# Attention on one core: a slot's projection chunks side by side, and the third and fourth tile's transposes and value products merged

**Profile.** One profiled execution on the slowest core, in us unless ns is written; L12 is line 12 of the kernel. 1 busy time (PEld: TensorE's weight loads), 2 busy tenths in 40 slices (PEclk: granted clock), 3 DMA queues, 4 the chain that ended last, 5 costly groups with the idle time before them and its releaser, 6 DMA issues. The chain is left out here.

```text
span 3822.7 us, 62170 instructions
## 1 busy us (share of the span) xinstructions
PE 3656.3 (96%) x21540; PEld 3000.5 (78%) x21540; DVE 2513.4 (66%) x5812; ACT 2551.3 (67%) x5267; POOL 2240.1 (59%) x2321
## 2 busy tenths in 40 slices
PE   7999995999999999988999999999999996999998
PEld 5888874878888787876888888888888885788886
DVE  7888874888878888764444444444444443788886
ACT  6888884888888888873444444444444442788887
POOL 7777765787877778742333333333333333777775
PEclk9999997999999999998999999999999998999999
DMA  2111112001001010002000000000000001111111
GB/s 65 59 59 51 47 36 74 23 26 34 26 21 34 26 34 20 23 7 90 9 20 21 20 26 25 28 20 20 20 20 20 20 12 51 44 42 57 59 51 34
DMA packets 143253, 131.52 MB, mean 34 GB/s; under 512 B 6257, under 2 KB 141553, under 8 KB 142961
## 3 DMA queue, kind: packets, MB, share of 16 engines
q1 hardware_dynamic: 142960, 127.56, 10.5%
HBM read 93.99 MB, written 33.55 MB: 33 GB/s over the span
## 5 line engine op out<-in xcount | busy, mean ns | idle before, releaser
L415 POOL TENSOR_SCALAR L_probs<-L_probs,L_row_recip 128x512 f32<-128x512 f32 x1024 | 699.4, 699 | 316.3 <-DVE L_row_recip L662 310.6
L1288 POOL TENSOR_TENSOR L_a<-L_a_full,L_a 128x512 fp32r<-128x512 f32 x256 | 335.7, 1311 | 817.8 <-ACT L_a_full L1337 817.6
L521 ACT ACTIVATE L_probs<-L_probs,L_row_shift 128x512 f32<-128x512 f32 x1024 | 737.9, 721 | 78.6 <-DVE L_row_shift L653 77.6
L669 DVE TENSOR_TENSOR L_pT<-L_pT_ps,L_pT 128x512 fp32r<-128x512 f32 x1024 | 700.5, 685 | 83.6 <-ACT L_pT L531 70.4
L531 ACT ACTIVATE L_pT<-L_pT_ps 128x512 fp32r<-128x512 f32 x1024 | 609.2, 596 | 159.9 <-PE L_pT_ps L851 153.9
L868 PE MATMUL L_oT_ps<-L_pT,L_v_sb 128*128 128x512 f32 x2048 | 669.5, 429 | 11.3 <-ACT L_oT_part L506 11.3
L653 DVE CUSTOM_DVE_ANT_0 L_probs<-L_scores_ps,L_mask 128x512 f32<-128x512 f32 x1024 | 651.3, 686 | 1.8
L1335 ACT ACTIVATE L_a<-L_a_full 128x512 fp32r<-128x512 f32 x256 | 161.9, 632 | 665.5 <-DVE L_a_full L1451 665.3
L851 PE MATMUL L_pT_ps<-L_ident,L_probs 128*128 128x128 f32 x4096 | 588.7, 276 | 10.8 <-POOL L_probs L415 10.8
L851 PEld LDWEIGHTS L_pT_ps<-L_ident,L_probs 128*128 128x128 f32 x4096 | 468.7, 141 | 145.4 <-issue 67.4
L831 PE MATMUL L_scores_ps<-L_kT,L_qT 64*128 64x512 f32 x3072 | 439.3, 412 | 22.8 <-DVE L_hT_full L597 9.4
(11 more groups left out here) (148 smaller groups left out, 5918.7 us busy)
## 6 DMA issues: line engine op xcount, KB each, us to landing
L_x_sb<-x SPq DMA_DIRECT2D x64, 512.0 KB, 4.1
L_res<-x SPq DMA_DIRECT2D x64, 512.0 KB, 3.9
x<-L_res SPq DMA_DIRECT2D x48, 512.0 KB, 2.9
L_adj_sb<-adj SPq DMA_DIRECT2D x48, 256.0 KB, 4.9
out<-L_res SPq DMA_DIRECT2D x16, 512.0 KB, 2.9
L_adj_sb<-adj_t SPq DMA_DIRECT2D x16, 256.0 KB, 4.3
L_probs<-L_qkv SPq DMA_DIRECT2D x2, 768.0 KB, 6.8
L_probs<-L_qkv SPq DMA_DIRECT2D x1, 1536.0 KB, 9.0
```

Source lines behind the costliest of these rows:

```text
L415: nc.gpsimd.tensor_scalar(part, part, row_recip[:, h % 4, q:q + 1], 1.0, ALU.mult, ALU.mult,).then_inc(probs_ready, 1)
L521: nc.scalar.activation(part, part, ACT.Exp, bias=row_shift[:, h % 4, q:q + 1], scale=-1.0, accum_out=row_sum[:, h % 4, q:q + 1],).then_inc ...
L669: nc.vector.tensor_tensor(pT[LO][:, i % RING], pT_ps[:, i % BANKS], exact(pT[HI][:, i % RING]), ALU.subtract).then_inc(pT_lo, 1)
L1288: nc.gpsimd.tensor_tensor(a_sb[LO][:, t], a_full[:, t], exact(a_sb[HI][:, t]), ALU.subtract).then_inc(tanh_lo, 1)
```

**Starting point.**

- time, median of 3 runs: 3823.24 us (3821.82 to 3823.71)
- the profiled execution: its own time, its span: 3824.38 us, 3822.7 us
- TensorE busy, mean granted clock: 3656.3 us (96%), 0.979
- VectorE, ScalarE, GpSimd busy: 66%, 67%, 59%
- high copy of a tile on ScalarE (L531): 596 ns mean, x1024
- low copy of a tile on VectorE (L669): 685 ns mean, x1024
- TensorE, transposes (L851) and value products (L868): 588.7 us in 4096, 669.5 us in 2048

**Task.**

```python
def attention(h, adj, Wq, Wk, Wv, Wo, bo):
    q, k, v = split_heads(h @ Wq), split_heads(h @ Wk), split_heads(h @ Wv)
    sim = einsum('bhid,bhjd->bhij', q, k) * HEAD ** -0.5
    attn = softmax(where(adj[:, None], sim, -finfo.max))
    return einsum('bhij,bhjd->bhid', attn, v) @ Wo + bo

# each layer n
h = maximum(layernorm(x), 0.0)
x = x + layer_n(h, adj)
```

**Change tried.** Three engines' orders inside an attention slot are changed alike. TensorE does the slot's last chunks (v, or x0 and x1) right behind its first (k or q); then it transposes the third and fourth tile, then does the value products of the third and fourth tile. ScalarE and VectorE copy the third tile behind the last chunks, before the fourth. On VectorE the second reciprocal and the norm's steps 2 and 3 change places. No instruction is added or removed.

```diff
@@ ScalarE, slot(h)
                     next_exps(2)
                     chunk("k", 0)
                     chunk("q", 1)
-                    pT_first(h, 2)
                     next_exps(3)
                     chunk("v", 0)
                     chunk("x0", 1)
                     chunk("x1", 1)
+                    pT_first(h, 2)
                     pT_first(h, 3)
@@ VectorE, slot(h)
                     norm_steps(j, a, 0, 1)
                     chunk("k", 0)
                     chunk("q", 1)
-                    pT_rest(h, 2)
+                    norm_steps(j, a, 2, 3)
                     if exists(j + 1):
                         recip(j + 1, a, 1)
-                    norm_steps(j, a, 2, 3)
                     chunk("v", 0)
                     chunk("x0", 1)
                     chunk("x1", 1)
                     norm_steps(j, a, 4)
+                    pT_rest(h, 2)
                     pT_rest(h, 3)
@@ TensorE, slot(h)
                     times_values(h - 1, 1)
                     chunk("k", 0)
                     chunk("q", 1)
-                    transpose(h, 2)
-                    times_values(h - 1, 2)
                     chunk("v", 0)
                     chunk("x0", 1)
                     chunk("x1", 1)
+                    transpose(h, 2)
                     transpose(h, 3)
+                    times_values(h - 1, 2)
                     times_values(h - 1, 3)
```

**Estimate beforehand.** TensorE, 96% busy, was taken to bound the attention layers. From 3823.2 us, +10 for the order of blocks and -15 for saved waits gave about 3818 us, range 3801 to 3836.

**Effect.** The edit saved 0.8% of the run time.

The changed kernel takes 3791.53 us, median of 4 runs (3789.53 to 3796.5), beside 3822.86 us before: a ratio of 0.992, with a 95% interval of 0.9903 to 0.9937. It is 31.3 us faster.

The account below looks back on a forecast made before the run.

Parts of the forecast that it names:

- The order of TensorE's blocks: TensorE's attention slots: one merged pair takes 1.86 us against 1.82 for two separate pairs, 0.04 us in all 256 slots, +10 us.
- The waits: Next scores' waits for VectorE to read the last chunk's bank, 9.4 us in 15 and 5.3 in 28, should go: -15 us.
- No new waits for the tiles' banks: Third tile's copies start later, but transposes reusing their bank come after value products, next scores and four transposes: no new waits.
- The way to slower: Tiles' copies queue at slot's end, VectorE reaches masks late, TensorE held 0.1 us per slot; with order's 10 us, +36 us.

**Why the prediction was wrong.**

The forecast was 3818 us with a range down to 3801; 3791.5 came, beside 3822.9 before. The sum's direction was right, though a gain of over 0.2% had been given no more chance than a time within 0.2% (0.37 each). The gain that came was six times the 5 us forecast.

The main cause of the outcome lies in the 43 of 256 slots (one head of a batch each) whose last projection chunks are the transposed input h (h slots). TensorE's next scores have to wait until VectorE has read that chunk, and VectorE reads it behind ScalarE's copy. ScalarE now comes to the chunk 0.5 us sooner (6.22 instead of 6.74 us after the slot's start), since the third tile's copy, 0.48 us, no longer stands ahead of it. So the reading ends 0.54 instead of 1.02 us after these scores begin (in layer 1 1.04 instead of 1.44). They take 1.62 instead of 2.06 us in 28 slots and 2.10 instead of 2.48 in 15 (means): 17.9 of the 30.0 us by which the attention layers got shorter. With the new order in just these 43 slots the kernel took 3806.9 us, 16.8 less than before; with it in all the others 3818.0 us, 5.8 less.

- **The order of TensorE's blocks, +10 us.** Of the forecast's two terms this one failed most. It set two separate pairs of a tile's transposes and value products at 1.82 us and one merged pair at 1.86, and charged the 0.04 us in every slot. Both were priced by blocks with other neighbours. In the kernel before, the value products ahead of the next scores take 0.64 us and not the 0.55 of those ahead of a chunk, so the two separate pairs come to 1.905 us (means of 119 slots). The merged pair stands behind a chunk and ahead of scores, and takes 0.79 + 1.11, 1.901 us. With the chunks first and nothing merged, the same work took 1.90 us also. The blocks cost the same merged or not.
- **The waits, -15 us.** Right in place, too small, and for half a reason. The list of waits gave 14.7 us. But it counts idle time from the modelled end of the matmul before: a wait listed as 0.19 us lengthened the scores by 0.47, and by the starts of blocks these scores lost 26.6 us. What was saved is 17.9 us, and 8.7 are still lost. The forecast's reason was 0.9 us more TensorE work between chunk and scores, by which layer 1's wait should have vanished as well. The end of the reading moved by 0.48 us only, and by 0.40 in layer 1, as it goes by ScalarE's turn: with TensorE's h chunk put back behind the merged transposes, so that 0.8 us less lay between, the scores took 1.71 us, and not the 2.06 of before. That both copying engines take the chunk before the tile was the half that was right. It needs TensorE's half: with ScalarE's and VectorE's orders changed and TensorE's kept, the kernel was 18.9 us slower than before, and with TensorE's order alone changed 162 us slower.
- **What the sum left out.** The h slots themselves, the slots with output-projection chunks (y slots) in layers 0 and 3, and the ends of the layers got shorter by 3.8, 3.4 and 4.9 us in the two timelines, 12 us with no term in the forecast. Of the h slots' gain 2.9 us is in their own first scores. The ends come to 78.5 to 81.4 us in the five profiled kernels in which TensorE does the chunks first outside the h slots, and to 83.4 to 86.0 in the three in which it doesn't; by which wait is not shown. Why the y chunk's matmuls follow one another faster (0.1136 instead of 0.1178 us each) is open.
- **No new waits for the tiles' banks.** Nearly right: one new wait came for the low copies, 3.3 us in 6 times.
- **The way to slower, 3859 us.** It was to come from the two tiles' copies in a row at the slot's end, with VectorE late at the next masks. The copies do stand in a row, and in layers 0 and 3 VectorE starts the masks 1.46 instead of 1.31 us after the scores' start (medians), but TensorE lost no 0.1 us a slot by it: 76 slots with k and v chunks that do not follow an h slot take 8.17 us each before and after. The slowing that did come with half of the change is of another kind: with TensorE's order and the old copies the chunks were read late, and the scores waited for them in some 200 slots.

So 10 us were charged that aren't there, 3 us of saved wait lay beyond the term, and 12 us lay in places without a term: 25 of the 26.5 us between the forecast and the result.

**What to carry to other kernels.**

Where engines share a ring of buffers and each goes through its own fixed list, move an item in all lists together, or measure the mismatch: here the whole change saved 31 us and its halves cost 19 and 162, while TensorE's h chunk alone put behind the merged transposes gave back only 5.5 of the 31. What a wait costs is read from the starts of the blocks around it and not from the listed idle time, and a block is priced by one that stands between the same neighbours. To shorten a wait on a copy, look for the copying engine's turn first: what stands ahead of the item in its list, and what it stands waiting for there.

**What the runs showed of the hardware that was not expected.**

A wait can hide from the list altogether: with the new order only in the slots that end with a chunk of transposed input (h), the list of TensorE's waits shows none of the scores for the h chunk, and in layer 1 these scores still took 2.00 us instead of 1.59.

ScalarE doesn't pass over an item that isn't ready. With ScalarE's and VectorE's orders changed and TensorE's kept, ScalarE waited 77.3 us for v chunks, with the third tile's transposes finished and next in its list. The Trainium skill says the same in "TensorE: Matmul & The Clock Gate", in the section "Architectural detail: the array is 16× 32×32, not 1× 128×128": ScalarE and VectorE work through their queues strictly in order, while TensorE can pull weight loads ahead. The trace agrees for ScalarE, with these 77.3 us in 111 waits.
